# Softmax bounds of an attention and mixture-of-experts kernel: head norms by one-hot matmuls on many partitions in place of one-partition steps

**Profile.** The page is one execution under the profiler, slowest core; times in us unless marked ns, Lnnn a source line. Parts: engine busy times, 40 slices in busy tenths (PEclk is TensorE's granted clock), DMA queues, the critical chain, the costliest instruction groups (busy, mean ns, idle before and its releaser), DMA issues.

```text
span 6691.9 us, 58634 instructions; the slowest of 8 cores (6660.3 to 6691.9 us)
## 1 busy us (share of the span) xinstructions
PE 5534.9 (83%) x22905; PEld 2360.4 (35%) x23312; DVE 1631.0 (24%) x2346; ACT 1213.4 (18%) x1448; POOL 836.7 (13%) x663
## 2 busy tenths in 40 slices
PE   4555677786777859799999999998899999999992
PEld 2222222222222214344444444443344444444441
DVE  1222155352543520211111011113311111111113
ACT  1222155362553621000000000000100000000000
POOL 0000044251442520000000000000000000000000
PEclk8787866767667669899999999999899999999996
DMA  5443402214022041334434433444733433433343
GB/s 139 111 113 76 83 13 52 37 29 92 15 48 44 19 94 63 82 73 77 73 74 84 74 68 73 78 75 97 187 62 73 83 71 74 85 74 62 76 79 125
DMA packets 85420, 503.08 MB, mean 75 GB/s; under 512 B 11936, under 2 KB 20256, under 8 KB 42784
## 3 DMA queue, kind: packets, MB, share of 16 engines
q0 software_dynamic: 57888, 377.58, 30.5%
q1 hardware_dynamic: 24960, 104.94, 4.6%
q10 hardware_dynamic: 2304, 16.78, 0.6%
HBM read 834.88 MB, written 41.94 MB: 131 GB/s over the span
## 4 chain that ended last, share of the span: by engine, by line
PE 73%; ACT 7%; DVE 6%; DMA 6%; issue 4%; POOL 1%; another core or an unknown queue 1%; SPq 0%; ACTq 0%; DVEq 0%; POOLq 0%
PE pp L960 18%; PE pp L912 9%; PE pp L918 9%; PE pp L909 8%; PE pp L915 8%; PE pp L340 4%; ACT etmp L650 4%; PE pp L691 4%; PE pp L786 3%; PE pp L295 3%; DMA sob<-SPS 2%; PE pp L635 2%; PE pp L639 2%; POOL ebig L666 1%; DMA wbuf<-WV 1%
## 5 line engine op out<-in xcount | busy, mean ns | idle before, releaser
L960 PE MATMUL pp<-dwnw,he 128*128 128x512 bf16 x5520 | 1223.7, 381 | 52.4 <-DVE he L932 46.2
L909 PE MATMUL pp<-xnT_h,gupw 128*128 128x512 bf16 x2702 | 1029.6, 381 | 89.6 <-DVE he L932 62.3
L912 PE MATMUL pp<-xnT_h,gupw 128*128 128x512 bf16 x2816 | 1073.2, 381 | 7.5 <-DVE msk L872 1.6
L918 PE MATMUL pp<-xnT_h,gupw 128*128 128x512 bf16 x2816 | 1072.0, 381 | 5.9
L915 PE MATMUL pp<-xnT_h,gupw 128*128 128x512 bf16 x2704 | 1030.0, 381 | 0.0
L960 PEld LDWEIGHTS pp<-dwnw,he 128*128 128x128 bf16 x5632 | 552.8, 98 | 723.3 <-issue 69.4
L925 ACT ACTIVATE silu_t<-pp 128x1024 bf16<-128x1024 f32 x176 | 179.8, 1022 | 3274.1 <-PE pp L918 3274.1
L666 POOL TENSOR_TENSOR ebig<-etmp,ebl 128x1024 bf16<-128x1024 bf16 x256 | 622.4, 2447 | 564.9 <-ACT etmp L650 293.2
L650 ACT ACTIVATE etmp<-pp,negc 128x1024 bf16<-128x1024 f32 x512 | 548.3, 1111 | 125.1 <-PE pp L639 98.2
L666 DVE TENSOR_TENSOR ebig<-etmp,ebl 128x1024 bf16<-128x1024 bf16 x256 | 464.4, 1830 | 376.5 <-PE pp L691 242.9
L976 DVE SCALAR_TENSOR_TENSOR acc<-pp,combT,acc 128x512 f32<-128x512 f32 x448 | 305.3, 744 | 815.5 <-PE pp L960 815.5
(11 more groups left out here) (104 smaller groups left out, 2813.3 us busy)
## 6 DMA issues: line engine op xcount, KB each, us to landing
gupw<-GUP POOLq DMA_DIRECT2D x176, 1024.0 KB, 9.5
dwnw<-DWN POOLq DMA_DIRECT2D x64, 1408.0 KB, 12.7
wbuf<-WQ POOLq DMA_DIRECT2D x64, 512.0 KB, 5.1
ebl<-EBL POOLq DMA_DIRECT2D x16, 1536.0 KB, 10.4
xbuf<-X ACTq DMA_DIRECT2D x16, 1024.0 KB, 8.3
wbuf<-WK POOLq DMA_DIRECT2D x32, 512.0 KB, 6.4
xbuf<-X SPq DMA_DIRECT2D x16, 1024.0 KB, 13.2
wbuf<-WV POOLq DMA_DIRECT2D x32, 512.0 KB, 6.0
```

The lines of the kernel that those rows point to most:

```text
L909: P.op("tensor", lambda e, sl=sl, k=k, gb=gb: e.matmul(pp[gb][:, 0, :], gupw[:, sl, k, 0:128], xnT_h[:, k, 0:512], start=(k == 0), stop=(k ...
L912: P.op("tensor", lambda e, sl=sl, k=k, gb=gb: e.matmul(pp[gb][:, 1, :], gupw[:, sl, k, 0:128], xnT_h[:, k, 512:1024], start=(k == 0), stop ...
L918: P.op("tensor", lambda e, sl=sl, k=k, ub1=ub1: e.matmul(bank8(ub1), gupw[:, sl, k, 128:256], xnT_h[:, k, 512:1024], start=(k == 0), stop= ...
L960: P.op("tensor", lambda e, sl=sl, k=k, m=m: e.matmul(bank8(m), he[:, k, m * 128:(m + 1) * 128], dwnw[:, sl, k, :], start=(k == 0), stop=(k ...
```

**Timings so far.**

| what | value |
|---|---|
| time, median of 2 runs | 6841.76 us (6754.01 and 6929.5) |
| the profiled execution's own time | 6693.43 us |
| its span on the slowest core | 6691.9 us (all cores 6660.3 to 6691.9) |
| TensorE matmul busy | 5534.9 us, 83% of the span |
| VectorE busy | 1631.0 us, 24% |
| ScalarE busy | 1213.4 us, 18% |
| GpSimd busy | 836.7 us, 13% |
| chain that ended last, share of TensorE / ScalarE / VectorE / DMA | 73% / 7% / 6% / 6% |

**Task.**

```python
xn = _layernorm(x, axis=-1)                      # x: (4, 4096, 2048)
# attention: 32 query heads, 8 key/value heads, head size 64
q = (xn @ Wq.T + bq) / 8                          # as (b, heads, n, 64)
k = xn @ Wk.T + bk
v = xn @ Wv.T + bv
sim = einsum('bghnd,bhsd->bghns', q, k) + alibi_bias
attn = softmax(sim)
s = einsum('bghns,bhsd->bghnd', attn, v) @ Wo.T
# experts: 8, of which each token uses 2
ffn = sum_e combine[:, e] * ((silu(xn @ gate_e.T) * (xn @ up_e.T)) @ down_e.T)
out = x + s * silu(ffn)
```

**Modification.** The two halves of a 128-row tile hold two heads. Before, one matmul for each half sums the squares into one row on one partition, and VectorE takes the maximum of that row. After, a one-hot matrix sends the sums of each head to a partition of its own, so that the matmuls of all tiles accumulate in one PSUM bank and one reduction takes all maxima: 8 partitions for a key group, 32 for a query chunk. Key maxima are kept for each group, reduced once at the end of the first stage, and spread from 8 to 32 partitions by a matmul with a loaded selection matrix. The bound is then computed on 32 partitions at once, transposed to one row by TensorE, and broadcast to 128 partitions by one matmul in place of 32. The unused function `norms` is dropped.

```diff
-        kmax2 = sbuf("kmax2", [1, 64], F32)
-        qmax2 = sbuf("qmax2", [1, 64], F32)
         tiny = sbuf("tiny", [1, 64], F32)
+        ohk = sbuf("ohk", [128, 4, 8], BF16)
+        sel = sbuf("sel", [8, 32], F32)
+        kmaxg = sbuf("kmaxg", [8, 9], F32)
+        kqb = sbuf("kqb", [32, 1], F32)
+        qn = sbuf("qn", [32, 2], F32)
...
-        P.op("vector", lambda e: e.memset(kmax2[:], 0.0), inc=sV)
+        P.op("vector", lambda e: e.memset(ohk[:], 0.0), inc=sV)
+        P.wait("vector", sV)
+        for t in range(4):
+            P.op("vector", lambda e, t=t: e.memset(ohk[0:64, t, 2 * t:2 * t + 1], 1.0), inc=sV)
+            P.op("vector", lambda e, t=t: e.memset(ohk[64:128, t, 2 * t + 1:2 * t + 2], 1.0), inc=sV)
...
                 P.wait("tensor", sS, v_sq)
-                for hf in range(2):
-                    j = 2 * t + hf
-                    nb = 7 if j % 2 == 0 else 6
-                    wait_free("tensor", ("bank", nb))
-                    if nb == 6:
-                        wait_free("tensor", ("bc",))
-                    v_nm = P.op("tensor", lambda e, hf=hf, sl=sl, nb=nb: e.matmul(
-                        bank(nb)[0:1, :], ones_b16[64 * hf:64 * hf + 64, 0:1],
-                        sqb[64 * hf:64 * hf + 64, sl, 0:512],
-                        start=True, stop=True), inc=sT)
-                    P.wait("vector", sT, v_nm)
-                    slot = 32 + (j % 32)
-                    v_r = P.op("vector", lambda e, slot=slot, nb=nb: e.tensor_reduce(
-                        tiny[0:1, slot:slot + 1], bank(nb)[0:1, :],
-                        axis=AX, op=ALU.max), inc=sV)
-                    free_set(("bank", nb), (sV, v_r))
-                    if nb == 6:
-                        free_set(("bc",), (sV, v_r))
-                    red.append((j, slot))
+                if t == 0:
+                    P.wait("tensor", sV, ohq_ready)
+                    wait_free("tensor", ("bank", 7))
+                P.op("tensor", lambda e, t=t, sl=sl: e.matmul(
+                    pp4[0:32, :], ohq[:, t, :], sqb[:, sl, 0:512],
+                    start=(t == 0), stop=(t == 15)), inc=sT)
                 free_set(("sqb", sl), (sT, sT.v))
-            P.wait("vector", sV)
-            for col, slot in red:
-                P.op("vector", lambda e, col=col, s0=slot: e.tensor_copy(
-                    qmax2[0:1, col:col + 1], tiny[0:1, s0:s0 + 1]), inc=sV)
-            P.wait("vector", sV)
+            P.wait("vector", sT, sT.v)
+            v_qr = P.op("vector", lambda e: e.tensor_reduce(
+                qn[0:32, 0:1], pp4[0:32, :], axis=AX, op=ALU.max), inc=sV)
+            free_set(("bank", 7), (sV, v_qr))
             return sS.v
...
         def compute_negc(qc_idx):
             P.wait("vector", sV)
-            for h in range(NQ):
-                t, base = q_tile_of_head(h)
-                qcol = 2 * t + (1 if base else 0)
-                kv = h // NG
-                P.op("vector", lambda e, h=h, qcol=qcol, kv=kv: e.tensor_tensor(
-                    tiny[0:1, h:h + 1], qmax2[0:1, qcol:qcol + 1], kmax2[0:1, kv:kv + 1], ALU.mult),
-                    inc=(sV if h == NQ - 1 else None))
-            P.wait("scalar", sV)
-            P.op("scalar", lambda e: e.activation(tiny[0:1, 0:32], tiny[0:1, 0:32], AF.Sqrt), inc=sS)
-            P.wait("vector", sS)
-            P.op("vector", lambda e: e.tensor_scalar(tiny[0:1, 0:32], tiny[0:1, 0:32], -1.0, None, ALU.mult), inc=sV)
-            P.wait("tensor", sV)
-            wait_free("tensor", ("bank", 6))
-            wait_free("tensor", ("bc",))
-            for h in range(NQ):
-                P.op("tensor", lambda e, h=h: e.matmul(
-                    bank(6)[:, h:h + 1], onesf[0:1, 0:128], tiny[0:1, h:h + 1],
-                    start=(h == 0), stop=(h == NQ - 1)), inc=(sT if h == NQ - 1 else None))
-            P.wait("vector", sT)
+            v_p = P.op("vector", lambda e: e.tensor_tensor(
+                qn[0:32, 1:2], qn[0:32, 0:1], kqb[0:32, 0:1], ALU.mult), inc=sV)
+            P.wait("scalar", sV, v_p)
+            v_sq = P.op("scalar", lambda e: e.activation(
+                qn[0:32, 1:2], qn[0:32, 1:2], AF.Sqrt), inc=sS)
+            P.wait("vector", sS, v_sq)
+            v_n = P.op("vector", lambda e: e.tensor_scalar(
+                qn[0:32, 1:2], qn[0:32, 1:2], -1.0, None, ALU.mult), inc=sV)
+            P.wait("tensor", sV, v_n)
+            wait_free("tensor", ("bank", 7))
+            v_tp = P.op("tensor", lambda e: e.transpose(
+                pp4[0:1, 0:32], qn[0:32, 1:2], eyef[0:32, 0:32]), inc=sT)
+            P.wait("vector", sT, v_tp)
+            v_cp = P.op("vector", lambda e: e.tensor_copy(tiny[0:1, 0:32], pp4[0:1, 0:32]), inc=sV)
+            P.wait("tensor", sV, v_cp)
+            v_bc = P.op("tensor", lambda e: e.matmul(
+                pp4[:, 0:32], onesf[0:1, 0:128], tiny[0:1, 0:32],
+                start=True, stop=True), inc=sT)
+            P.wait("vector", sT, v_bc)
             P.wait("vector", sS2)
-            v_nc = P.op("vector", lambda e: e.tensor_copy(negc[:, 0:32], bank(6)[:, 0:32]), inc=sV)
-            free_set(("bank", 6), (sV, v_nc))
-            free_set(("bc",), (sV, v_nc))
+            v_nc = P.op("vector", lambda e: e.tensor_copy(negc[:, 0:32], pp4[:, 0:32]), inc=sV)
+            free_set(("bank", 7), (sV, v_nc))
...
         def knorm_group(grp):
+            nb = 6 if grp % 2 == 0 else 7
+            P.wait("tensor", sV, bq8_ready)
+            wait_free("tensor", ("bank", nb))
+            if nb == 6:
+                wait_free("tensor", ("bc",))
             for t in range(4):
                 sl = (grp * 4 + t) % 2
                 wait_free("scalar", ("sqb", sl))
                 v_sq = P.op("scalar", lambda e, t=t, grp=grp, sl=sl: e.activation(
                     sqb[:, sl, 0:512], kT[:, t, grp * 512:grp * 512 + 512], AF.Square), inc=sS)
                 P.wait("tensor", sS, v_sq)
-                for hf in range(2):
-                    j = grp * 8 + t * 2 + hf
-                    nb = 7 if j % 2 == 0 else 6
-                    wait_free("tensor", ("bank", nb))
-                    if nb == 6:
-                        wait_free("tensor", ("bc",))
-                    v_mm = P.op("tensor", lambda e, hf=hf, sl=sl, nb=nb: e.matmul(
-                        bank(nb)[0:1, :], ones_b16[64 * hf:64 * hf + 64, 0:1],
-                        sqb[64 * hf:64 * hf + 64, sl, 0:512],
-                        start=True, stop=True), inc=sT)
-                    P.wait("vector", sT, v_mm)
-                    v_r = P.op("vector", lambda e, nb=nb: e.tensor_reduce(
-                        tiny[0:1, 0:1], bank(nb)[0:1, :], axis=AX, op=ALU.max), inc=sV)
-                    free_set(("bank", nb), (sV, v_r))
-                    if nb == 6:
-                        free_set(("bc",), (sV, v_r))
-                    P.wait("vector", sV)
-                    col = 2 * t + hf
-                    P.op("vector", lambda e, col=col: e.tensor_tensor(
-                        kmax2[0:1, col:col + 1], kmax2[0:1, col:col + 1], tiny[0:1, 0:1], ALU.max), inc=sV)
-                    P.wait("vector", sV)
+                P.op("tensor", lambda e, t=t, sl=sl, nb=nb: e.matmul(
+                    bank(nb)[0:8, :], ohk[:, t, :], sqb[:, sl, 0:512],
+                    start=(t == 0), stop=(t == 3)), inc=sT)
                 free_set(("sqb", sl), (sT, sT.v))
+            P.wait("vector", sT, sT.v)
+            v_r = P.op("vector", lambda e, nb=nb, grp=grp: e.tensor_reduce(
+                kmaxg[0:8, grp:grp + 1], bank(nb)[0:8, :], axis=AX, op=ALU.max), inc=sV)
+            free_set(("bank", nb), (sV, v_r))
+            if nb == 6:
+                free_set(("bc",), (sV, v_r))
...
+        P.wait("vector", sV)
+        P.op("vector", lambda e: e.tensor_reduce(
+            kmaxg[0:8, 8:9], kmaxg[0:8, 0:8], axis=AX, op=ALU.max), inc=sV)
+        P.wait("tensor", sV)
+        wait_free("tensor", ("bank", 7))
+        v_selmm = P.op("tensor", lambda e: e.matmul(
+            pp4[0:32, 0:1], sel[0:8, :], kmaxg[0:8, 8:9], start=True, stop=True), inc=sT)
+        P.wait("vector", sT, v_selmm)
+        v_kqb = P.op("vector", lambda e: e.tensor_copy(kqb[:, 0:1], pp4[0:32, 0:1]), inc=sV)
+        free_set(("bank", 7), (sV, v_kqb))
...
+        def head_of_qcol(j):
+            return 4 * (2 * (j // 8) + (j % 2)) + (j % 8) // 2
+
+        P.op("vector", lambda e: e.memset(ohq[:], 0.0), inc=sV)
+        P.wait("vector", sV)
+        for t in range(16):
+            h0, h1 = head_of_qcol(2 * t), head_of_qcol(2 * t + 1)
+            P.op("vector", lambda e, t=t, h0=h0: e.memset(ohq[0:64, t, h0:h0 + 1], 1.0), inc=sV)
+            P.op("vector", lambda e, t=t, h1=h1: e.memset(ohq[64:128, t, h1:h1 + 1], 1.0), inc=sV)
+        ohq_ready = sV.v
...
+    SELp = np.zeros((8, 32), f32)
+    SELp[np.arange(32) // 4, np.arange(32)] = 1.0
```

(64 more changed lines are left out.)

**After the run.** The kernel now needs 2.8% less time.

The change made the kernel 2.85% faster: the ratio of the times after to those before is 0.9715, 95% interval 0.9669 to 0.9761. In many executions of both kernels one die or both ran for part of the time at a lower granted clock and took longer (the median of all 11 runs after is 7155.96 us): ratios and whole times here are of the others, and of the profiled execution after (6969.94 us), in which cores 2 to 5 were at 0.74 to 0.79 in the projections already, only cores 0, 1, 6 and 7 are read, up to the output projection. Applied to the 6841.76 us of before, the ratio gives 6647 us, inside the range given.

What follows compares the result with a forecast made beforehand. It took in-order engine work in series at the softmax bounds, key norms and query norms as the limit; 70 + 50 + 13 - 2 = 131 us (1.9%) led from 6841.76 to 6710 us. Predicted: 6700, 8 in 10 between 6555 and 6800.

Steps and rivals of the forecast that it cites:

- the range given: Whole kernel time: 8 in 10 between 6555 and 6800 us, around a predicted 6700 us.
- Bounds: Between a chunk's last query norm and first score matmul: one short chain of about 3.1 us, saving 17.6 us four times, 70 us.
- Key norms: From a key group's first square to the next group's first read: 10.52 to about 4.2 us, saving 6.3 eight times, 50 us.
- The doubt that the next input tiles would come too late: At the key norms: input tiles issued by ScalarE just before may arrive only then, so part of the 50 us may be lost.
- Query norms: In the query tiles: one norm matmul in place of two saves 0.2 us 64 times, 13 us.
- the way to the other side: Projection and attention stages: thinner TensorE work lowers the granted clock, matmuls lengthen, time ends at 6860 us; no separate chance given.
- Additions: About 42 small memsets under the first loads, one small load (1 us) and one selection matmul (1 us): 2 us added.
- the even odds at the 2% line: Whole kernel: chance of faster by over 2% 0.48, within 2% 0.5, slower by over 2% 0.02.
- The base: Time before from which the savings were subtracted: the median of 6841.76 us, of two times 175 us apart.

**Why the prediction came out as it did.**

The measured outcome is 2.85% faster (ratio 0.9715, interval 0.9669 to 0.9761); the forecast was 131 us, 1.9%. 177.6 us are gained by the start of the output projection, in three parts: 69 us in the bounds, 43 to 48 us in the key norms, and 59 us in the query projections (59 to 69, by the core). Of the last, about 44 us are a higher granted clock of TensorE, and that part was not foreseen.

- **Bounds: the step was right.** The forecast was 17.6 us four times, 70 us, for 32-fold one-element work replaced by one step of each kind. From the last norm matmul to the first score matmul the first chunk went from 20.24 to 2.88 us, and all four together became 69.3 us shorter. In the trace of the kernel before with nothing but its 32 broadcast matmuls made one, 52.6 us of this came.
- **Key norms: right.** The forecast was 6.3 us a group, 50 us, for eight rounds of matmul, reduction and running maximum made one. The step of a group went from 10.52 to 4.05 us and the stage ended 48.4 us earlier in the two traces compared; the kernel after with only the old key norms put back took 6570.56 us, 43 us more. The doubt that the next input tiles would come too late was unfounded: the reads of the next group ran without a pause.
- **Query norms: the term that was mis-sized.** The forecast was 0.2 us a tile, 13 us, because one norm matmul is less than two. The tile did get 0.24 us shorter (5.82 to 5.58 us), 15 us, but the second matmul was not the reason. With the kernel after's norm matmul in two halves of 64 rows the tile took 5.60 us; the other 0.22 us are two waits. In the old form TensorE waited for a bank ahead of each of the two small matmuls of a tile. Both waits had long been fulfilled, but each still cost 0.11 us there. That the size of this step came out was luck.
- **The clock: not in the sum.** The projections got 59.3 us shorter and not 15, as the granted clock in them rose from 0.86-0.87 to 0.94-0.98. The forecast had named the clock only as the way to the other side, on the ground that less TensorE work would lower it. The opposite happened: what had kept it low was the old form's two waits in a tile with its two small matmuls. The proof is the kernel before with these waits placed one line earlier, ahead of a wait that is needed anyway: same matmuls, same reductions, and the projections took 368.3 us in place of 430.8, the kernel a ratio of 0.9899 (0.9870 to 0.9928). And the converse: the kernel after with its norm matmul in two halves took 372.4 us for the projections, and 443.6 with a fulfilled wait ahead of each half. One such wait ahead of a single 128-row matmul did not lower the clock (0.95 to 0.98).
- **The chance of it could have been seen.** The trace of before shows projection tiles of 3.63 and 5.31 us taking turns with the same 16 matmuls. Such a stage runs at both levels of the clock already, and there a change of TensorE's pattern, here one of 0.22 us in a tile of 5.8, must be priced with either.
- **Additions: not visible.** The forecast was 1 us for the load of the selection matrix and 1 us for its matmul; no row stood behind either. Both lie in the first stage, which ended 48.4 us earlier with them in it, and the memsets of the queries' one-hot matrix lie under the load of the first query weights.
- **Chances and base.** The sum of 131 us, 1.9%, put the even odds at the 2% line; with the clock it is well past it. The base was too high: it was the median of the two times then known, 6754.01 and 6929.5 us, where four of the five times compared lie at 6702 to 6711. From there the kernel after takes 6519 to 6529 us, under the range's lower end of 6555; the 6647 us that lie inside it are the ratio on the high base. The range held by luck of its base, with a gain that was a third too small.

What stays open is what exactly the clock follows. It was low (0.83 to 0.87) in the four kernels that had two 64-row matmuls with a wait ahead of each and 2.19 us between the projections of two tiles. It was high with the same two matmuls in 1.96 us, with two of 128 rows in 2.17 us, and with one of 128 rows in 2.06 us. One or 32 output columns give the same on both sides, and 64 rows by themselves, with no wait between, do not lower it. The length of the stretch is excluded as the sole cause only up to 2.17 us: one of 2.19 us or more with 128-row matmuls was not run, so neither it nor a joint effect of rows, waits and length is shown. The Trainium skill says, in "TensorE: Matmul & The Clock Gate", Part 1, that the gate passes half or all of the 2.4 GHz pulses by how busy TensorE has been recently, and in "A second HAM failure mode: psum-queue depth-cycling" that short idle times between groups of matmuls can make it swing between the two. The traces of before agree with both (matmuls every 0.43 or 0.22 us, and tiles that take turns, with pauses of 1.76 us).

**What to carry to other kernels.**

On TensorE here not even a fulfilled wait was free (0.11 us each): put those that will have passed anyway ahead of the one that really holds. Where a stage's granted clock lies between the two levels (0.86 here), look for tiles of the same work with different lengths, and price a change there with the clock at either level. Take the base from the times that repeat, not from a median of two that lie 175 us apart. Steps of one element on one partition, in loops over heads, are worth laying out along the partitions: the one-hot matrix does it within a matmul that is done anyway.

**What the runs showed that was not expected.**

- A wait on a semaphore that already has its value took TensorE 0.11 us (with one added in each tile, the pause went from 1.65 to 1.76 us and the pitch from 5.58 to 766.31 - 760.62 = 5.69).
- Two matmuls of 64 rows, on different halves of the array and into different banks, took 0.38 to 0.39 us together, as one of 128 rows does; with a wait ahead of each 0.50, and two of 128 rows 0.59.
- A shorter tile ran at a higher clock: taking 0.22 us of waits out of each of the 64 tiles of the kernel before (14 us) brought 62.5 us in the projections.
- The 32 one-column fp32 broadcast matmuls were 64 on TensorE, 0.215 us each (13.78 us); one of 32 columns took 0.54 us up to the next instruction.
